# Taking unread TensorE products out from between a mixture of experts and a delta-rule stage

**Trace summary.** The page is one execution under the profiler, slowest core; times in us unless marked ns, Lnnn a source line. Parts: engine busy times, 40 slices in busy tenths (PEclk is TensorE's granted clock), DMA queues, the critical chain, the costliest instruction groups (busy, mean ns, idle before and its releaser), DMA issues. The chain is left out here.

```text
span 420.0 us, 6279 instructions; the slowest of 8 cores (414.3 to 420.0 us)
## 1 busy us (share of the span) xinstructions
PE 372.1 (89%) x2177; PEld 295.3 (70%) x2177; DVE 269.4 (64%) x634; ACT 237.2 (56%) x490; POOL 185.1 (44%) x187
## 2 busy tenths in 40 slices
PE   0898969999989989898899698977878998999995
PEld 0333457777778768677687588877656776899995
DVE  5478649887737635565667666667878576356454
ACT  3768658478736496896452610313666877764420
POOL 2340644486846575655581916002016513345410
PEclk9999968999979999998999989998999999999999
DMA  6895130000000000000000594000200000000001
GB/s 150 211 255 169 47 105 0 2 0 1 2 1 0 2 0 0 2 1 0 2 0 2 170 297 134 2 2 0 102 1 2 1 2 2 2 2 2 0 2 50
DMA packets 18926, 18.07 MB, mean 43 GB/s; under 512 B 2704, under 2 KB 15344, under 8 KB 18768
## 3 DMA queue, kind: packets, MB, share of 16 engines
q1 hardware_dynamic: 18752, 17.62, 14.9%
q10 hardware_dynamic: 144, 0.07, 0.1%
HBM read 17.15 MB, written 0.52 MB: 42 GB/s over the span
## 5 line engine op out<-in xcount | busy, mean ns | idle before, releaser
L1065 POOL TENSOR_TENSOR m_hT_low<-m_hs,m_hT_high 128x512 fp32r<-128x512 f32 x63 | 84.6, 1349 | 53.0 <-ACT m_hT_high L991 52.6
L1200 DVE TENSOR_TENSOR m_hs<-m_hs,bank 128x512 f32<-128x512 f32 x64 | 43.7, 683 | 55.3 <-ACT m_hs L985 28.8
L985 ACT ACTIVATE m_hs<-bank 128x512 f32<-128x512 f32 x64 | 38.4, 600 | 28.2 <-PE bank L134 28.1
L991 ACT CAST m_hT_high<-m_hs 128x512 fp32r<-128x512 f32 x64 | 39.6, 618 | 15.8 <-DVE m_hs L1200 15.7
L1463 POOL CAST l_slots_high<-l_slots_now 128x512 fp32r<-128x512 f32 x8 | 4.9, 610 | 53.8 <-DVE l_slots_now L2081 53.8
L2178 DVE SCALAR_TENSOR_TENSOR second_work<-bank,kept_bu,second_work 128x256 f32<-128x256 f32 x32 | 14.0, 480 | 22.2 <-ACT second_work L1924 22.2
L1924 ACT ACTIVATE second_work<-bank,kept_bg 128x256 f32<-128x256 f32 x32 | 13.4, 471 | 23.5 <-PE bank L134 23.5
L920 PE MATMUL bank<-m_hT_high,down_high 128*128 128x512 f32 x64 | 26.0, 406 | 0.2 <-DVE m_hT_low L1268 0.2
L921 PE MATMUL bank<-m_hT_low,down_high 128*128 128x512 f32 x64 | 25.7, 402 | 0.0
L922 PE MATMUL bank<-m_hT_high,down_low 128*128 128x512 f32 x64 | 25.7, 401 | 0.0
L1609 PE MATMUL bank<-l_xT_high,seT 128*128 128x256 f32 x64 | 21.4, 335 | 1.9 <-DVE l_xT_low L2024 1.9
(11 more groups left out here) (525 smaller groups left out, 1151.0 us busy)
## 6 DMA issues: line engine op xcount, KB each, us to landing
stage<-in_w_gate_dram SPq DMA_DIRECT2D x8, 256.0 KB, 4.2
stage<-in_w_up_dram SPq DMA_DIRECT2D x8, 256.0 KB, 4.6
stage<-in_w_down_dram SPq DMA_DIRECT2D x8, 256.0 KB, 6.9
wg<-in_Wg_dram SPq DMA_DIRECT2D x1, 2048.0 KB, 12.1
wu<-in_Wu_dram SPq DMA_DIRECT2D x1, 2048.0 KB, 19.3
second_work<-in_bd_dram SPq DMA_DIRECT2D x1, 1024.0 KB, 6.5
const<-in_const_dram SPq DMA_DIRECT2D x1, 704.0 KB, 7.4
X<-in_x_dram SPq DMA_DIRECT2D x2, 256.0 KB, 4.8
```

Source lines behind the costliest of these rows:

```text
L985: nc.scalar.activation(hs[m % DEPTH][:, :], gate_bank[m % 2][:, :], ACT.Silu).then_inc(s["silu"], 1)
L991: nc.scalar.copy(hT[m % DEPTH][0][:, :], hu[m % DEPTH]).then_inc(s["hh"], 1)
L1065: nc.gpsimd.tensor_tensor(hT[m % DEPTH][1][:, :], hu[m % DEPTH], hT[m % DEPTH][0][:, :].bitcast(F32), ALU.subtract).then_inc(s["h"], 1)
L1200: v.tensor_tensor(hu[m % DEPTH], hs[m % DEPTH][:, :], up_bank[m % 2][:, :], ALU.mult).then_inc(s["hu"], 1)
```

**Old kernel.**

- time, median of 3 (lowest to highest): 424.04 us (421.96 to 430.52)
- time of the profiled execution: 421.54 us
- its span, slowest core (core 2): 420.0 us
- spans of the 8 cores: 414.3 to 420.0 us
- mean granted TensorE clock, by core: 0.967 to 0.988
- busy PE / PEld / DVE / ACT / POOL: 89% / 70% / 64% / 56% / 44%
- chain that ended last: PE / DVE / ACT: 31% / 6% / 4%
- the identity products, TensorE (96, median 220 ns): 223.9 to 230.3 us

**Computes.**

```python
x = x + _L0_attn_ref(_layernorm(x), ...)
x = x + _L0_ffn_ref(_layernorm(x), ...)
x = x + _L1_attn_ref(_layernorm(x), ...)
x = x + _L1_ffn_ref(_layernorm(x), ...)

def _L0_ffn_ref(x, ...):
    ...
    g = jnp.einsum('bsh,ehf->ebsf', x, w_gate)
    u = jnp.einsum('bsh,ehf->ebsf', x, w_up)
    h = jax.nn.silu(g) * u
    expert_out = jnp.einsum('ebsf,efh->ebsh', h, w_down)
    ...
    out = jnp.einsum('ebsh,bse->bsh', expert_out, cw)

def _L1_attn_ref(x, ...):
    ...
    def step(S, inp):
        q_t, k_t, v_t, a_t, b_t = inp
        ...
        Sk = jnp.einsum('bij,bj->bi', S, k_t)
        S = a * (S - b * (Sk[:, :, None] * k_t[:, None, :])) + b * (v_t[:, :, None] * k_t[:, None, :])
        o = jnp.einsum('bi,bij->bj', q_t, S)
        return (S, o)
```

**Change tried.** The two calls of `idle_products` and the helper go. Nothing else is changed; the wait for `start.s["X"]` and the transposes stay where they were.

```diff
                 for m in range(ALL - LAG, ALL):
                     down(m)
                 pe.wait_ge(start.s["X"], 1)
-                idle_products(24)
                 turn_out(1, banks[1])
-                idle_products(72)
```

```diff
-                def idle_products(n):
-                    for _ in range(n):
-                        mm(gate_bank[0][:, 0:P], ident16[:, :], ident16[:, :], start=True, stop=True)
```

**Estimate beforehand.** It took the mixture's VectorE chain to set the stage's end and slower TensorE groups on the delta stage's chain to add time: 424.0 - 0 + 2.5 = 426.5 us, 80% range 422 to 430.5.

**Effect.** The kernel now needs 0.63% more time.

| | before | changed |
|---|---|---|
| median of 21 runs, us | 424.04 | 425.54 |
| ratio (95% interval) | | 1.0063 (1.0040 to 1.0086) |
| profiled execution, us | 421.54 | 425.0 |
| span of its slowest core, us | 420.0 (core 2) | 423.5 (core 6) |
| spans of its 8 cores, us | 414.3 to 420.0 | 420.6 to 423.5 |

The changed kernel is slower, by 0.6% or about 2.7 us (0.0063 x 424), which is clear of the noise and well inside 2%. It makes 96 products fewer and is busy for 3.3 us less on TensorE, and it takes longer. The lowest mean clock of a core fell from 0.967 to 0.960, and the highest from 0.988 to 0.968: no core got through without a loss of clock.

A forecast was written before the change was run, and what follows sets the result against it.

The forecast's parts named there:

- No direct gain, because the products end 0.1 us ahead of VectorE: At the mixture's end, no removed product lies on the path that sets the end: direct gain 0 us, at most 0.1.
- The clock falls in the 5.8 us of idleness and covers the start of the delta stage: TensorE, idle from 226.28 to 232.07 us, drops to a clock close to 1.2 GHz, still low as the delta stage starts.
- The three groups take twice their time, +2.5 us: Three successive TensorE groups at the delta stage's start, on the chain ending last, take twice 2.47 us at half clock.
- The low level may last longer and stretch the work behind, 2 to 3 us more: Behind the delta stage's first groups, a longer low clock would stretch later work by some 2 to 3 us more.
- Against that, the fall at 243, some 11 us into the delta stage, may move or vanish and give back about 1.5 us: The existing clock fall at 243 us may move or vanish, a credit of about 1.5 us (0.48 of 3 us).
- The first 24 products are worth nothing: the transposes behind them wait for VectorE anyway: Ahead of the mixture's last transposes, the first 24 products gave no direct gain, since the transposes still waited for VectorE's sum.

**Why the prediction was right, and where a step was off.**

The main cause of the measured outcome is TensorE's clock. The unread products cost nothing, since they lay in waits for VectorE. Without them TensorE stood idle for 1.6 us ahead of the mixture's last transposes and for 5.8 us behind them; its granted clock fell to 0.50, stayed there for 10.3 us, and work on the chain ran at about half the rate: the first three groups of the delta stage took 4.16 us on average and not 2.47. With the 24 products back and the 72 left out the loss stayed whole (mean span of the cores 421.9 us, against 421.7 without any and 419.0 with all 96), with first groups of 4.37 us; with the 72 back and the 24 left out these groups were at 2.46 us again. The forecast of 426.5 us, slower by about 2.5 and within 2%, met 425.54, slower by 1.5 in the medians and by 0.63% or 2.7 us in the ratio.

- *No direct gain, because the products end 0.1 us ahead of VectorE.* Right. From the normalisation's end to the next stage it takes 1.67 us with and without them.
- *The clock falls in the 5.8 us of idleness and covers the start of the delta stage.* The start was covered on all 8 cores. The fall itself came sooner than was said, 1.5 to 2.3 us after the mixture's last product, before that idleness or as it began; with the 24 products in place it came inside it, 2.7 to 3.7 us after the last transposes. The Trainium skill says in "TensorE: Matmul & The Clock Gate", in the part on what is actually happening, that the default state is the throttled one and activity releases it. The trace agrees: on the slowest core 0.50 at 229 to 232 us with TensorE idle, still 0.50 with it fully busy at 235 to 238, and full again from about 239.
- *The three groups take twice their time, +2.5 us.* Mis-sized. They took +2.07 on the slowest core and +1.7 on the mean of the cores. On seven cores the clock was back before the third group was through; on the slowest it was not, and even there the groups took 1.8 times as long (4.54 for 2.47) and not twice.
- *The low level may last longer and stretch the work behind, 2 to 3 us more.* It did not, at this place. The clock was back 3.3 to 4.5 us after the stage's start, before the next work of TensorE on the chain that ended last.
- *Against that, the fall at 243, some 11 us into the delta stage, may move or vanish and give back about 1.5 us.* This step failed. The fall did not vanish: it came on 8 of 8 cores, where 5 had had it, and on seven of them it lasted 6.8 to 6.9 us where it had lasted 3.4 to 3.5. With the wait ahead of it filled by 34 more unread products the mean core span dropped by 2.4 us in the changed kernel and by 1.4 in the kernel before, so the change made this fall dearer by about 1 us. It was counted as a possible credit and was a debit.
- *The first 24 products are worth nothing: the transposes behind them wait for VectorE anyway.* True of the wait and wrong of the clock. Without them the clock fell at about the end of the 1.6 us wait on most cores. In the changed kernel that let the transposes take up to 1.09 us for 0.66, and the way from the mixture's end to the next stage grew from 7.97 to 8.35 us. With only the 24 left out the mean core span rose by 1.1 us, but there the 72 behind them ran partly at half clock and held the stage's end 0.8 to 1.3 us longer, which the changed kernel does not have. Where the 72 were out as well, the runs show no worth of the 24: 421.9 us with them and 421.7 without.

So it is luck that the sum's 2.5 us is so close to the measured 2.7, for errors met: its one term was too large by 0.8 us, and the 0.4 us of the transposes, read from the traces alone, and the roughly 1 us of the longer later fall were missing from it. The pieces as measured, 1.7, 0.4 and about 1 us, add up to 3.1 us; the 0.4 us over the measured 2.7 is not accounted for and lies within what the two occasions of measurement can differ by.

Unless the later wait itself was filled, the worse later fall goes with the open boundary: 7 or more of 8 cores had the long form where the 72 products were out, none where all were in, and 2 of 8 where only the 24 were out. Why idleness ten microseconds earlier lengthens a later fall is not settled. The slower start also moves the later wait to another moment and shortens it on most cores (2.0 us for 2.3), and no run here separated the two.

**What to carry to other kernels.**

Work that nobody reads can be worth its place: before you take it out, look not for who waits for its result, which is no one, but at what the engine does in its stead, and at the granted clock of the stretch that follows. A product in a wait of TensorE is free as long as it ends before the engine that sets the end of the wait; one that runs beyond holds that end up, as the 72 did by 0.8 to 1.3 us when they ran partly at half clock. In a kernel on eight cores judge such a change by the mean of the cores too. Here mean losses of 2.7 and 2.9 us came with ratios of 1.006 and 1.003, whose intervals overlap, and in the kernel before the mean varies by 0.7 us from run to run where the time of the slowest core varies by 1.4.

**What the hardware showed that was not expected.**

- A wait of 1.6 us was enough. On 7 of 8 cores with only the 24 products left out, the granted clock fell to 0.50 some 1.6 to 2.1 us after the mixture's last product, and came back 3.4 to 3.5 us later, though TensorE was kept busy from the end of the wait. With the 24 in place and the 72 left out it fell 2.7 to 3.7 us after the last transposes, at a different distance on each core. "TensorE: Matmul & The Clock Gate" of the Trainium skill tells, in its part on seeing it yourself, of a logged return to the low level 5.2 us after the last matmul; in these traces it comes sooner.
- Whether a wait of about 2 us brings a fall is not decided by its length. In one execution of the kernel before, seven cores had the same 2.3 us wait some 9 us into the stage, and the clock fell on four of them and not on three; the eighth, with waits of 1.6 and 2.0 us, fell too. Cores 1, 4 and 6, which did not, took 17.9 us from the stage's first transposes to VectorE's `first_inverse`, where the others took 19.5 or 20.7. On core 2 the fall came 1.9 us after that wait was over.
- 34 products of a 128 x 128 identity, 2.06 us in all, removed that fall on every core in both kernels that had them.
